# A two-layer block with routed experts: the transfers of the block ends beside retention move to another queue, and their steps are laid out anew

## The diff under test

SyncE gets a function `back_transfers` that issues the loads and stores of every G beside a head (L) or a retention (R), in order, behind that stage's other SyncE transfers; `back` on ScalarE and VectorE becomes a version without those transfers, in which the two multiplications come two steps behind the two silus, and the last mixture (M) keeps the old `back1`. The first two G of layer 0, in attention and the first head, keep the old `back0`. `BESIDE` and two tables of ranks and masks are laid out so that each of the new G begins with the first step of a chunk: of batch 0's group norm both halves now come beside the retention of batch 1, and of batch 1's both beside the second mixture. In the last retention, G of batch 7 begins at step 20 in place of step 16.

```diff
@@ -53,13 +53,13 @@
 
 
 
-RANKS_R = {0: {5: 0, 6: 1}, 1: {0: 2, 1: 3}}
+RANKS_R = {0: {4: 0, 7: 1}, 1: {0: 2, 1: 3}}
 RANKS_M = {(1, 0): {1: 4, 4: 5, 8: 6, 12: 7}}
 ROW_R = {0: (1, 0, 1), 1: (2, 1, 0)}
 ROW_M = {(1, 0): (16, 1, 1)}
 
 
-STEPS_R = {0: {(0, 0): ("table", 0, 1), (4, 3): ("mask", 1, 0), (5, 3): ("mask", 1, 1)},
+STEPS_R = {0: {(0, 0): ("table", 0, 1), (3, 3): ("mask", 1, 0), (5, 3): ("mask", 1, 1)},
            1: {(0, 3): ("mask", 1, 3), (1, 0): ("table", 1, 0)}}
 
 
@@ -67,21 +67,21 @@
 
 NORMED = {("R", 1): [0], ("R", 2): [1], ("R", 3): [2], ("R", 4): [3], ("R", 5): [4], ("R", 6): [5], ("R", 7): [6]}
 free = lambda n: [("free", n)]
-BESIDE = {("R", 0): [*(("S", 0, PER + j) for j in range(PER)), ("E", 0), ("E", 1), ("G", 0, 2), ("G", 0, 3), ("N", 0, 1)],
+BESIDE = {("R", 0): [*(("S", 0, PER + j) for j in range(PER)), ("E", 0), ("G", 0, 2), *free(1), ("E", 1), *free(3), ("G", 0, 3)],
           ("L", 2): [("E", 2), ("K", 2)],
-          ("R", 1): [("E", 3), *(("S", 1, j) for j in range(PER)), ("N", 0, 0), *free(2), ("N", 1, 1)],
-          ("M", (0, 1)): [("N", 1, 0)],
-          ("R", 2): [*free(8), ("G", 0, 4), *free(2), ("G", 0, 5), ("G", 0, 6)],
-          ("L", 4): [("E", 4), ("G", 0, 7)],
+          ("R", 1): [("E", 3), *(("S", 1, j) for j in range(PER)), ("N", 0, 1), ("N", 0, 0)],
+          ("M", (0, 1)): [("N", 1, 1), ("N", 1, 0)],
+          ("R", 2): [*free(8), ("G", 0, 4), *free(1), ("G", 0, 5), *free(1), ("G", 0, 6)],
+          ("L", 4): [("G", 0, 7), ("E", 4)],
           ("L", 6): [("E", 5), ("K", 4)],
           ("M", (1, 0)): [*free(1), ("K", 5), ("E", 6), ("K", 6), ("E", 7), ("K", 7), *free(3), ("T", 1), *free(3),
                           *(("S", 1, PER + j) for j in range(PER)), ("N", 2, 1)],
           ("R", 3): [("N", 2, 0), *free(14), ("N", 3, 1)],
-          ("R", 4): [("N", 3, 0), *free(14), ("N", 4, 1), *free(2), ("G", 1, 0)],
+          ("R", 4): [("N", 3, 0), *free(14), ("N", 4, 1), *free(4), ("G", 1, 0)],
           ("M", (1, 1)): [("N", 4, 0), *free(8), ("G", 1, 1), *free(14), ("G", 1, 2)],
-          ("R", 5): [*free(12), ("G", 1, 3), ("N", 5, 1), *free(6), ("G", 1, 4)],
-          ("R", 6): [("N", 5, 0), *free(8), ("G", 1, 5), *free(4), ("N", 6, 1)],
-          ("R", 7): [("N", 6, 0), ("G", 1, 6), *free(7), ("G", 1, 7), ("N", 7, 1)]}
+          ("R", 5): [*free(16), ("G", 1, 3), ("N", 5, 1), *free(3), ("G", 1, 4)],
+          ("R", 6): [("N", 5, 0), *free(11), ("G", 1, 5), ("N", 6, 1)],
+          ("R", 7): [("N", 6, 0), *free(3), ("G", 1, 6), *free(8), ("G", 1, 7), ("N", 7, 1)]}
 
 
 def constants():
@@ -463,6 +463,36 @@
                     sp.wait_ge(xn1_out[(2, 3)[b - 3]], 16)
                 sp.dma_start(xTr[b % 2], d_xT[b]).then_inc(xT_in[b % 2], 16)
 
+            def back_transfers(kind, k):
+
+                for what, *of in BESIDE.get((kind, k), ()):
+                    if what != "G":
+                        continue
+                    layer, b = of
+                    if layer == 0:
+                        sp.wait_ge(x1_out, 16 * b)
+                        sp.wait_ge(ln_xn[1], NT * b)
+                        sp.dma_start(tx[:], x_load[:, b * NT:(b + 1) * NT, :]).then_inc(tx_in, 16)
+                        sp.wait_ge(s_out[b % 2], 16 * (b // 2 + 1))
+                        sp.dma_start(flat(ts), d_s[b]).then_inc(ts_in, 16)
+
+                        sp.wait_ge(x1_ready, 2 * (b + 1))
+                        sp.dma_start(d_x1[b], flat(tx)).then_inc(x1_out, 16)
+                        sp.wait_ge(ln_xn[1], NT * (b + 1))
+                        sp.dma_start(d_xn[1][b], flat(xn1[place1(b)])).then_inc(xn1_out[place1(b)], 16)
+                    else:
+                        if b:
+                            sp.wait_ge(y_out, 16 * b)
+                        else:
+                            sp.wait_ge(x1_out, 16 * B)
+                            sp.wait_ge(ln_xn[1], NT * B)
+                        sp.dma_start(flat(tx), d_x1[b]).then_inc(tx_in, 16)
+                        if b + 1 < B:
+                            sp.wait_ge(ret_out[b % 2], 16 * (b // 2 + 1))
+                            sp.dma_start(flat(ts), d_ret[b]).then_inc(ts_in, 16)
+                            sp.wait_ge(y_ready, 2 * (b + 1))
+                            sp.dma_start(y_store[:, b * NT:(b + 1) * NT, :], tx[:]).then_inc(y_out, 16)
+
             input_of(0)
             weights(0)
             input_of(1)
@@ -508,6 +538,7 @@
                         transposed_in(1)
                     if k == 2:
                         transposed_in(2)
+                    back_transfers(kind, k)
                     if k == 6:
                         transposed_in(3)
                 elif kind == "R":
@@ -517,6 +548,7 @@
                         for c in NORMED.get((kind, b), ()):
                             sp.wait_ge(g_done, 2 * (c + 1))
                             sp.dma_start(d_ret[c], flat(ret[c % 2])).then_inc(ret_out[c % 2], 16)
+                        back_transfers(kind, b)
             sp.wait_ge(y_ready, 2 * B)
             sp.dma_start(y_store[:, (B - 1) * NT:B * NT, :], tx[:]).then_inc(y_end, 16)
             sp.wait_ge(y_end, 16)
@@ -682,7 +714,19 @@
                 yield
 
             def back(layer, b):
-                return back1(b) if layer else back0(b)
+
+
+                mixture_silu(layer, b, 0)
+                yield
+                mixture_silu(layer, b, 1)
+                yield
+                yield
+                yield
+                if layer == 0:
+                    rooted(B + b)
+                    yield
+                    yield
+                    yield
 
             def normed(b, h):
                 for s in range(5):
@@ -701,7 +745,7 @@
             def beside(kind, k):
                 for what, *of in BESIDE.get((kind, k), ()):
                     if what == "G":
-                        yield from back(*of)
+                        yield from (back1(of[1]) if kind == "M" else back(*of))
                     elif what == "N":
                         yield from normed(*of)
                     elif what == "E":
@@ -1177,7 +1221,25 @@
                 yield
 
             def back(layer, b):
-                return back1(b) if layer else back0(b)
+
+                yield
+                yield
+                for h in range(2):
+                    if layer == 0:
+                        end_block(0, b, h)
+                        ins = ln_stats_half(tx, h)
+                    elif b + 1 < B:
+                        end_block(1, b, h)
+                    if layer == 0 and h == 1:
+                        ln_stats_end(ins)
+                    yield
+                if layer == 0:
+                    yield
+                    ln_root(B + b)
+                    norm1(b, 0)
+                    yield
+                    norm1(b, 1)
+                    yield
 
             def route(b):
                 router_choose(1, b)
```

## The computation

```python
# x: 8 x 1024 x 128, f32
xn = layernorm(x)
s  = softmax_attention(xn)                  # one head, 8 batches
g  = silu(moe(xn, experts=8,  top_k=2))     # routed experts
x  = x + s * g                              # end of layer 0, "back" of layer 0
xn = layernorm(x)
s  = retention(xn, heads=8)                 # rope, silu(q), silu(k), silu(v), decay; group norm of the result
g  = silu(moe(xn, experts=32, top_k=4) + swiglu_shared(xn))
x  = x + s * g                              # end of layer 1, "back" of layer 1
```

## Baseline

| what | value |
|---|---|
| median of 3 runs | 1837.7 us |
| profiled execution: its own time | 1840.0 us |
| profiled execution: span | 1838.2 us |
| TensorE (PE) busy | 1636.3 us, 89% |
| VectorE (DVE) busy | 1109.0 us, 60% |
| ScalarE (ACT) busy | 963.0 us, 52% |
| GpSimd (POOL) busy | 1054.6 us, 57% |
| mean granted TensorE clock | 0.954 |
| chain that ended last, by engine | PE 39%, POOL 33%, DVE 10%, issue 9%, DMA 4%, ACT 3% |
| GpSimd's gathers (L610) on that chain | 23% |
| DMA `ts<-d_s` on that chain | 2% |

### One profiled run, no edit

How to read it: one execution, slowest core, us unless ns; L and a number is a source line. 1 busy time by engine, 2 the same in 40 slices (tenths; PEclk the granted TensorE clock), 3 DMA queues, 4 the chain that set the end, 5 groups by cost and what they waited for, 6 DMA issues and landing times.

```text
span 1838.2 us, 33367 instructions
## 1 busy us (share of the span) xinstructions
PE 1636.3 (89%) x11440; PEld 1438.0 (78%) x11440; DVE 1109.0 (60%) x2756; ACT 963.0 (52%) x1685; POOL 1054.6 (57%) x918
## 2 busy tenths in 40 slices
PE   6999998998997899998876788999988888999996
PEld 4877777876787688887864678898987878989886
DVE  4555753555677587555644787666565555666756
ACT  3555553365574556335533444666554455666654
POOL 0000671087487048748772037777888888888880
PEclk9999998998999889999987999999999989999998
DMA  4533436635342102576334478221459963433330
GB/s 126 181 121 121 154 100 201 214 67 174 123 127 97 57 28 88 144 188 113 106 117 164 118 198 231 67 70 54 73 98 236 253 151 72 85 67 68 63 72 12
DMA packets 245841, 220.47 MB, mean 120 GB/s; under 512 B 20784, under 2 KB 215728, under 8 KB 245680
## 3 DMA queue, kind: packets, MB, share of 16 engines
q0 software_dynamic: 64128, 63.75, 17.0%
q1 hardware_dynamic: 95632, 87.47, 16.2%
q10 hardware_dynamic: 85920, 67.12, 11.4%
HBM read 102.38 MB, written 115.88 MB: 119 GB/s over the span
## 4 chain that ended last, share of the span: by engine, by line
PE 39%; POOL 33%; DVE 10%; issue 9%; DMA 4%; ACT 3%; ACTq 0%; SPq 0%; POOLq 0%; DVEq 0%
POOL yk L610 23%; POOL rows_in L569 9%; PE psum L1579 5%; PE psum L1568 5%; PE psum L1672 4%; PE psum L1759 3%; PE psum L1630 2%; PE psum L1809 2%; PE psum L1749 2%; DMA ts<-d_s 2%; PE psum L1696 2%; PE psum L1770 1%; PE psum L1661 1%; PE psum L1738 1%; PE psum L1785 1%
## 5 line engine op out<-in xcount | busy, mean ns | idle before, releaser
L610 POOL DMA_INDIRECT yk<-rows_out,slots x384 | 592.2, 1542 | 227.6 <-issue 115.4
L569 POOL DMA_INDIRECT rows_in<-sc,slots x384 | 399.5, 1040 | 117.3 <-issue 88.4
L925 ACT ACTIVATE qT<-psum 128x512 f32<-128x512 f32 x256 | 139.9, 595 | 150.7 <-PE psum L1749 135.0
L1394 DVE TENSOR_TENSOR v<-psum,causal 128x512 f32<-128x512 f32 x128 | 87.9, 690 | 203.2 <-PE psum L1759 202.9
L564 POOL COPY sc<-wk 128x4 f32<-128x4 f32 x96 | 28.9, 301 | 313.3 <-DVE wk L1135 178.0
L1749 PE MATMUL psum<-ident,xT 128*128 128x128 f32 x1024 | 140.2, 281 | 57.2 <-ACT qT L925 56.7
L817 ACT COPY xT<-psum 128x512 f32<-128x512 f32 x256 | 144.7, 593 | 86.5 <-PE psum L1740 80.1
L1738 PE MATMUL psum<-w_hi,x_hi 128*128 128x512 f32 x384 | 170.1, 443 | 11.9 <-DVE x_lo L1370 7.0
L1749 PEld LDWEIGHTS psum<-ident,xT 128*128 128x128 f32 x1024 | 119.4, 144 | 73.8 <-issue 66.9
L1672 PE MATMUL psum<-gu,xeT 128*128 x928 | 158.9, 316 | 0.0
L1740 PE MATMUL psum<-w_hi,x_lo 128*128 128x512 f32 x384 | 153.6, 400 | 0.0
(11 more groups left out here) (182 smaller groups left out, 3406.6 us busy)
## 6 DMA issues: line engine op xcount, KB each, us to landing
xe<-rows_in SPq DMA_DIRECT2D x116, 264.0 KB
rows_out<-ye ACTq DMA_DIRECT2D x116, 256.0 KB
rows_in<-gu SPq DMA_DIRECT2D x44, 480.0 KB, 6.8
sc<-d_xn POOLq DMA_DIRECT2D x32, 256.0 KB, 3.8
rows_in<-sc,slots POOLq DMA_INDIRECT x384
yk<-rows_out,slots POOLq DMA_INDIRECT x384, 3.5
rows_in<-gu SPq DMA_DIRECT2D x11, 432.0 KB, 6.4
xa<-L_attn_X SPq DMA_DIRECT2D x8, 512.0 KB, 5.2
```

What stands on the lines that cost most here:

```text
L569: nc.gpsimd.indirect_dma_start(rows_in[layer][part_h], bass.IndirectOffsetOnAxis(ap=slots[layer][b][:, j:j + 1], axis=0), sc[at][:, t, :], ...
L610: nc.gpsimd.indirect_dma_start(back_place(layer, b)[:, t, :], None, rows_out[layer][part_of(b)], bass.IndirectOffsetOnAxis(ap=slots[layer] ...
L925: nc.scalar.activation(dst[:, h * BANK:(h + 1) * BANK], bank[2 + j % 2], ACT.Silu).then_inc(t_tT, 1)
```

## Expected

The prediction took late ts loads, then GpSimd at the end, to bound the kernel. Terms of 14, 4 and 4 less 2 gave 20 us, and the end 7: 1838 - 20 - 7 = 1811 us, range 1796 to 1827.

## On the chip

Run time went down by 2.7%.

The changed kernel takes 1791.07 us, the median of 4 runs (1783.17 to 1795.17), against 1838.03 us before (4 runs, 1837.39 to 1843.44). The ratio is 0.9733, with a 95% interval of 0.9695 to 0.9771: about 47 us faster. The profiled execution has a span of 1788.5 us (before 1838.2).

A forecast was written before the change was run, and what follows sets the result against it.

The forecast's parts named there:

- 14 us for the retention of batch 2: Retention of batch 2: SyncE issuing the ts loads early removes waits, while other block-end work partly holds the chunk; 14 us won.
- 4 us for the retention of batch 0: Retention of batch 0: ScalarE no longer holds its two block ends by waiting for results before storing them; 4 us won.
- 4 us for the head behind batch 2: Head behind the retention of batch 2: the wait for its late ts load vanishes; 4 us won.
- 2 us lost for the group norm moved into the second mixture: Second mixture: the group norm moved into it takes 2 us off the gain.
- GpSimd's work in layer 1 moves forward with the steps ahead of it: From about 1085 us: GpSimd's scatters and gathers hang on first-mixture steps of layer 1, so move forward by the same 20 us.
- 7 us at the end because GpSimd binds: Kernel end: GpSimd binds, and the last block end one chunk later leaves less work behind its last gather; 7 us won.
- A later start of the last mixture: Last mixture: starts later since SyncE waits for a block end before loading that mixture's rows; no separate size.
- The slower rival: Batch 3's later block end holds GpSimd's next load 12.7 us, retentions keep most length; end at 1845 us, slower chance 0.06.

## Review

### Why the prediction was too small

The prediction was 1811 us, 27 us below before; 47 us came. The direction was right, and the waits for late loads were real. The size of the largest term was wrong, as were the reason given for the retention of batch 0 and the engine said to bind the end. Up to the end of the first mixture of layer 1 the prediction counted 20 us, and 45.8 came; behind it 7 us, and 3.9 came.

**The main cause.** Beside the retention of batch 2 stand three block ends (silu, multiply, add, layer norm), and the stretch from its first retained tile to its last fell from 116.0 to 86.75 us, 29.3 of the 49.7 us between the two spans. TensorE had waited there 21.5 us in three waits for ScalarE's silus of the queries and keys, and ScalarE, which works in order, had been held by the block end: by a square root standing in the same chunk as the statistics it needs (16.5 us in two waits, up to 8.34 us at once, where VectorE had itself stood 5.55 us for a late load) and by the wait for the layer norm before a store (3.6 us once). The change takes both away: the loads and stores go to SyncE, and the square root comes one chunk behind the statistics. TensorE's wait for these silus fell to 0.3 us. The Trainium skill, PSUM — Partial Sum Buffer, Engine vs sequencer instructions, says that ScalarE's queue is strictly first in, first out; the trace agrees, with a table load and two silus issued only after the 8.34 us of waiting.

**The step that failed: 14 us for the retention of batch 2.** The prediction took the three loads, 16.1 us together, as what could be won and let layer norm, multiplications and table loads "hold the chunk in part". With the transfers alone moved and the old step order kept, that stretch became 14.9 us shorter and the kernel 18.5 (1819.57 us): the 14 us were the price of half of the change. The diff also puts two steps between silu and multiplication and the square root into the next chunk, and this was given no price. With only that order put back, the stretch was 19.1 us longer than in the changed kernel and the kernel took 1823.79 us. The work that was to stay did stay (VectorE 63.4 us busy in the stretch before and 63.8 after, ScalarE 60.0 and 58.4), but it fits beside TensorE's 86.0 once nobody stands in order behind it. The two halves are worth more together than apart. The transfers moved alone won 14.9 us, the new tables and step order alone 6.5, both 29.3. The waits say why: with the transfers alone ScalarE still stood for the statistics (8.4 us in two waits) and TensorE 9.7 us behind it; with the new order alone VectorE still stood 13.9 us for the loads and ScalarE 7.1 us for the layer norm before a store, and TensorE 16.2 us behind both.

**The clock.** About 5 us of the 29.3 are TensorE's own time. The same stretch before and after (start:end, length, busy us of PE, PEld, DVE, ACT and POOL with instructions, granted clock, DMA share, GB/s):

```profile
833.23:949.25 116.02, 91.04 (x649) 84.67 (x647) 63.39 (x156) 60.01 (x101) 88.46 (x72) 0.91 0.44 106
```

```profile
817.80:904.55 86.75, 86.02 (x649) 80.40 (x647) 63.78 (x156) 58.36 (x100) 71.03 (x52) 1.00 0.55 126
```

The same 649 matmuls took 91.04 us at a mean granted clock of 0.91 before and 86.02 at 1.00 after. The prediction counted only TensorE's idle time as what could be won.

**4 us for the retention of batch 0**, where ScalarE was said to be held by waiting for results before it stores them: it was 9.6 us (96.5 to 87.0), and that reason does not hold. With the stores alone given back to ScalarE the stretch kept its 87.0 us. Before, ScalarE had waited there 7.3 us in two waits for the statistics and 4.6 us once for the layer norm, and TensorE 8.6 us in three waits for the silus behind them; after, TensorE waited 1.2 us in two. Neither half won anything alone: with the transfers moved but the old tables and step order it was 97.2 us, with the new tables and order but the transfers on ScalarE 98.3 us, where VectorE stood 9.7 us for the loads of `ts`. With only the old step order put back into the changed kernel it was 100.5 us. So the step order and the early loads are both needed here, and the stores are not.

**4 us for the head behind batch 2**: about right. From the last retained tile of batch 2 to the first matmul of the mixture behind the heads it was 64.8 us before and 61.6 after, 3.2 us less; the first mixture of layer 1 then took 2.1 us more, so that only 1.1 us of the 3.2 was left behind that mixture. The load of `ts` is off the chain, but the block end's own steps, and the routing behind them, are on it in this head (start us, duration us, what):

```profile
924.37 0.70 DVE yk L1193
...
930.79 0.31 ACT std L657
...
931.36 2.14 DVE xa L1039 x8
...
934.82 1.31 DVE tix L1086 x9
...
938.21 3.59 PE psum L1863 x16
```

The move of the load is not the only way to these 3 us: with the new tables and step order but all transfers on ScalarE the same way took 60.6 us, with the transfers moved alone 60.7.

**2 us lost for the group norm moved into the second mixture**: none seen; that stretch was 0.8 us shorter, less than the 2 us by which it differs between runs of the same code (88.6 to 90.9 us).

**GpSimd's work in layer 1 moves forward with the steps ahead of it**: right. Its first gather of layer 1 began at 1281.16 us before and 1233.74 after, 47.4 us earlier, close to the 45.8 won ahead of it.

**7 us at the end because GpSimd binds**: wrong in its reason. The term was worked out from the last block end coming one chunk later behind GpSimd's last gather. GpSimd is busy nearly without a gap there, but ScalarE had waited only 3.5 us for that gather before. With the last block end alone put back four steps earlier, ScalarE waited 5.0 us for the gather, and the last retention became only 2.0 us longer (one run). What binds there in the changed kernel is TensorE, busy for 239.0 of the 243 us from 1500 to 1743 us. Behind the first mixture of layer 1 the kernel won 7.0 us in the retention of batch 5 and 3.9 in that of batch 7, about 2.0 of them from the later step, and lost 8.5 in the last mixture. In the retention of batch 5, before, VectorE had stood 5.4 us for a load of `ts`, ScalarE 10.9 us for VectorE's additions and TensorE 5.0 us for ScalarE; with the transfers moved alone that stretch is as short as in the changed kernel (93.0 us).

**A later start of the last mixture**: it was foreseen, without a number; the stretch became 8.5 us longer. TensorE's waits for that mixture's rows, before and after (us in total, times, longest):

```profile
PE psum L1661 <- DMA xe<-rows_in: 16.0, 13, 3.4
```

```profile
PE psum L1723 <- DMA xe<-rows_in: 29.1, 15, 4.8
```

That SyncE's wait for the block end explains it is not shown: with that block end kept on ScalarE the stretch came back to 154.2 us, but the retention ahead of it grew by 5.5 us and the time stayed (1790.18 us); with loads alone on SyncE, where it has no block end to wait for, TensorE waited only 10.2 us for rows and the stretch was still 161.8 us. The DMA engines were busy for 0.90 of this stretch before and 0.93 after; whether memory traffic sets its length was not tested by itself. The cause of these 8.5 us stays open.

**The slower rival**, GpSimd held by a later block end of batch 3 and retentions as long as before, did not come: GpSimd's next load, which waits for that block end, was held 0.33 us and began at 1530.31 us in place of 1577.77, 47.5 us earlier, and the retention of batch 5 became 7.0 us shorter.

### What to carry to other kernels

On an engine that works in order, a wait inside a block of side work can hold the main pipeline's next instruction, so look for what the engine waits for between two of the main pipeline's instructions: a load issued at its point of use, a result needed in the same round, a store behind a result. Take all of them away together, for one that is left can keep most of the loss (with only the old step order put back, 14 of the 47 us were left). Give transfers to an engine whose waiting holds nobody, put each use one round behind its producer, and before naming an engine as the limit of the end, look how long anyone waited for it there.

The Trainium skill, DMA: Bandwidth & Descriptors, Rules for kernel authors, advises to issue a DMA early, compute, and wait for its semaphore late. The runs agree: the loads issued by ScalarE at their point of use, and not by SyncE ahead of it, cost 15.1 us in the retention of batch 2 with the same step order, and with the stores on ScalarE in both kernels.

### What the hardware showed that was not expected

Waiting less gave TensorE clock as well: in the retention of batch 2 it had stood for up to 9.8 us at a time and was granted a mean of 0.91 of full speed, between its two levels of 1.2 and 2.4 GHz. Right behind a wait of 8.78 us that ended at 870.23 us the granted clock was 0.69 from 870 to 880 us, and from 880 to 890 us 1.00 again. With waits of TensorE gone the whole stretch was granted 1.00, 2.4 GHz, and the same matmuls took 5.0 us less.

Stores on an engine in order are not free even where the transfer itself is nobody's concern: 7.7 us for three block ends in that stretch, from waits of at most 3.6 us before the issue. They need not cost anything either: in the retention of batch 0, with two block ends, the same stores on ScalarE left the stretch at 87.0 us.
